# A new order of TensorE's work in an attention slot, with row-tiled subtraction of the maximum

**Profile.** One profiled execution on the slowest core, in us unless ns is written; L12 is line 12 of the kernel. 1 busy time (PEld: TensorE's weight loads), 2 busy tenths in 40 slices (PEclk: granted clock), 3 DMA queues, 4 the chain that ended last, 5 costly groups with the idle time before them and its releaser, 6 DMA issues.

```text
span 854.3 us, 13964 instructions
## 1 busy us (share of the span) xinstructions
PE 806.3 (94%) x4642; PEld 448.2 (52%) x4642; DVE 582.3 (68%) x1206; ACT 481.5 (56%) x651; POOL 201.7 (24%) x320
## 2 busy tenths in 40 slices
PE   3788998999999999999997999999999999999997
PEld 3655655565555556655553444444454445444443
DVE  6378877787877778786666666666666666666663
ACT  2244354656656565565546386666666666666664
POOL 5433443444344444441223100000000000000000
PEclk9989999999999999999999999999999999999999
DMA  9353723344453534435457322111122111111110
GB/s 326 150 197 150 253 62 128 101 141 128 125 150 103 160 116 136 121 107 157 161 172 253 97 93 62 63 50 47 57 61 61 61 61 61 61 61 48 46 62 37
DMA packets 48372, 95.87 MB, mean 112 GB/s; under 512 B 5455, under 2 KB 14671, under 8 KB 48327
## 3 DMA queue, kind: packets, MB, share of 16 engines
q1 hardware_dynamic: 46560, 92.20, 33.2%
q10 hardware_dynamic: 1767, 3.10, 1.1%
HBM read 68.00 MB, written 27.28 MB: 112 GB/s over the span
## 4 chain that ended last, share of the span: by engine, by line
PE 80%; DVE 10%; DMA 5%; issue 2%; ACT 1%; POOL 1%; SPq 1%; ACTq 0%
PE bank L739 13%; PE bank L741 13%; PE bank L763 13%; PE bank L668 12%; PE bank L602 10%; DVE part L1050 7%; PE bank L643 3%; PE bank L752 3%; DMA w_abs<-in_w_all 3%; PE bank L616 3%; PE bank L650 3%; PE bank L633 3%; DMA x_in<-in_x 2%; DVE w_sums L1115 1%; PE bank L620 1%
## 5 line engine op out<-in xcount | busy, mean ns | idle before, releaser
L739 PE MATMUL bank<-w_tern,xq_b 128*128 128x512 bf16 x512 | 195.0, 381 | 0.5 <-DVE hid L1190 0.5
L741 PE MATMUL bank<-w_tern,xq_b 128*128 128x512 bf16 x512 | 195.0, 381 | 0.0
L1190 DVE TENSOR_TENSOR hid<-bank,gate 128x512 f32<-128x512 f32 x128 | 88.5, 692 | 110.9 <-ACT gate L932 108.6
L932 ACT ACTIVATE gate<-bank,s_gu 128x512 f32<-128x512 f32 x128 | 87.6, 685 | 61.8 <-PE bank L741 57.6
L763 PE MATMUL bank<-w_tern,hid_t 128*128 128x512 bf16 x512 | 115.7, 379 | 2.0 <-ACT hid_t L946 1.4
L668 PE MATMUL bank<-wo_sb,att_t 128*128 128x512 f32 x256 | 116.6, 599 | 0.0
L939 ACT ACTIVATE hid<-hid,consts,hq 128x1024 f32<-128x1024 f32 x64 | 75.9, 1234 | 71.1 <-DVE hq L1207 71.1
L1193 DVE TENSOR_REDUCE hmax<-hid 128x1 f32<-128x512 f32 x128 | 87.8, 686 | 4.4
L1050 DVE TRANSPOSE_TENSOR_REDUCE part<-bank 128x16 f32<-128x512 f32 x128 | 80.3, 684 | 13.3 <-PE bank L620 13.3
L556 POOL TENSOR_TENSOR s_gu<-x_b,w_mean 128x2 f32<-128x2 f32 x32 | 6.3, 197 | 325.2 <-DMA x_b<-x_d 325.2
L763 PEld LDWEIGHTS bank<-w_tern,hid_t 128*128 128x128 bf16 x512 | 49.9, 98 | 62.3 <-issue 5.8
(11 more groups left out here) (106 smaller groups left out, 1279.6 us busy)
## 6 DMA issues: line engine op xcount, KB each, us to landing
w_abs<-in_w_all SPq DMA_DIRECT2D x24, 512.0 KB, 5.9
w_raw<-in_w_all SPq DMA_DIRECT2D x24, 512.0 KB, 5.0
x_d<-x SPq DMA_DIRECT2D x32, 256.5 KB, 3.0
x_b<-x_d SPq DMA_DIRECT2D x32, 256.5 KB, 2.7
x_in<-in_x SPq DMA_DIRECT2D x32, 256.0 KB, 4.2
x_res<-in_x SPq DMA_DIRECT2D x32, 256.0 KB, 3.9
out_y<-y_out SPq DMA_DIRECT2D x32, 256.0 KB, 2.0
w_d<-w_t SPq DMA_DIRECT2D x24, 256.0 KB, 5.2
```

The lines of the kernel that those rows point to most:

```text
L739: nc.tensor.matmul(gates[:], xq_b[:, four, c, :], w_tern[:, unit_place(u), c, :], start=(c == 0), stop=(c == KC - 1))
L741: mm_ = nc.tensor.matmul(ups[:], xq_b[:, four, c, :], w_tern[:, unit_place(FU + u), c, :], start=(c == 0), stop=(c == KC - 1))
L932: nc.scalar.activation(gate[:, u % 2, :], (where or GB[u % 2])[:], ACT.Silu, scale=s_gu[:, four, 0:1])\
L1190: nc.vector.tensor_tensor(hid[:, two, cols], (where or UB[u % 2])[:], gate[:, u % 2, :], ALU.mult)\
```

**Timings so far.**

| | before |
|---|---|
| time, median of 3 (range) | 856.5 us (855.02 to 858.27) |
| profiled execution, its span | 855.99 us, 854.3 us |
| PE, DVE, ACT, POOL busy | 806.3, 582.3, 481.5, 201.7 us |
| share of PE in the chain that ended last | 80% |
| mean granted TensorE clock | 0.988 |
| one slot in the middle (291.95 to 305.51), PE busy in it | 13.56 us, 13.28 us |
| the same slot, DVE and ACT busy | 10.45 us, 8.09 us |

**Computes.**

```python
x = x + attention(layernorm(x), ctx, ctx, mask)   # 8 x 512 queries, 8 x 120 keys, 16 heads of 32
x = x + ffn(layernorm(x))
# attention: q = (xn @ Wq + bq) / sqrt(32); k, v = ctx @ Wk + bk, ctx @ Wv + bv
#   scores = q @ k.T, masked; softmax over the keys; out = (attn @ v) @ Wo + bo
# ffn: quant(v) = round(v * 127 / max|v|) / (127 / max|v|), per row; weights ternary,
#   scaled by the mean of their absolute values
#   y = quant(silu(quant(x) @ w_gate) * (quant(x) @ w_up)) @ w_down
```

**Change tried.** On TensorE the output projection moves from the end of the slot to the place between the transposes of x and the transpose of the maxima, and works on the tile before the one it did (`s - 5`); its last quarter comes after the transpose of the maxima. The subtraction of the maximum comes ahead of the projection of q, and the projections of k and v go to the end. The subtraction uses 32 rows of the array for each head instead of 128; for this `part` holds the maxima of each head twice, and one VectorE instruction makes `mm` (the low part on half of the rows, the high part, negated, on the others). The lists of ScalarE, VectorE, GpSimd and the transfers are put in a matching order, and the work just after the slots moves with them. In the setup, `sign` takes the place of `head_a`.

```diff
-        part = sb("part", [P, HG * 16])
-        m_neg = sb("m_neg", [P, 32])
+        part = sb("part", [P, HG, 2, 16])
+        m_all = sb("m_all", [P, 32])
+        m_hi = sb("m_hi", [P, 32], F32R)
         mm = sb("mm", [P, 32], F32R)
         spread = sb("spread", [P, 16, 32], F32R)
-        pick = sb("pick", [P, HG, P], F32R)
+        pick = sb("pick", [P, P], F32R)
...
             def turn_max(s):
-                pe.wait_ge(part_out, s * HG + HG)
-                if s >= 7:
-                    pe.wait_ge(xq_out, s - 6)
-                nc.tensor.transpose(DEN[0:HG * 16, 0:P], part[:], ident[:]).then_inc(max_turned, 1)
+                pe.wait_ge(part_out, (s + 1) * (HG + 1))
+                if s >= 8:
+                    pe.wait_ge(xq_out, s - 7)
+                elif s == 0:
+                    pe.wait_ge(q_lo_out, 1)
+                nc.tensor.transpose(DEN[:, 0:P], part[:].rearrange("p h r j -> p (h r j)"), ident[:])\
+                    .then_inc(max_turned, 1)
 
             def take_max(s):
                 pe.wait_ge(spread_out, s + 1)
                 for hl in range(HG):
-                    nc.tensor.matmul(SC[hl][:], pick[:, hl, :], spread[:].rearrange("p j t -> p (j t)"),
-                                     start=False, stop=True, skip_group_check=True).then_inc(max_taken, 1)
+                    rows = slice(hl * DH, (hl + 1) * DH)
+                    nc.tensor.matmul(SC[hl][:], pick[rows, :], spread[rows].rearrange("p j t -> p (j t)"),
+                                     start=False, stop=True, skip_group_check=True,
+                                     tile_position=(hl * DH, 0)).then_inc(max_taken, 1)
...
                 if s + 1 < NS:
                     pe.wait_ge(m_out, s + 2)
                 else:
-                    pe.wait_ge(xq_out, s - 5)
+                    pe.wait_ge(xq_out, s - 6)
...
-            def project_o(t, where):
+            def project_o(t, where, chunks=range(G)):
                 b, j = t // TT, t % TT
                 if t == 0:
                     pe.wait_ge(wo_in, 16)
-                pe.wait_ge(att_out, b * G + G)
-                for m in range(G):
+                if 0 in chunks:
+                    pe.wait_ge(att_out, b * G + G)
+                for m in chunks:
                     mm_ = nc.tensor.matmul(where[:], att_t[:, b % 2, m, j * P:(j + 1) * P], wo_sb[:, m, :],
                                            start=(m == 0), stop=(m == G - 1))
-                mm_.then_inc(o_proj, 1)
+                if G - 1 in chunks:
+                    mm_.then_inc(o_proj, 1)
...
                     turn_x(s + 5, PJ)
+                if s >= 5:
+                    pe.wait_ge(v_out, min(s + 2, NS))
+                    if s == 31:
+                        pe.wait_ge(x1_out, 27)
+                    project_o(s - 5 if s < 31 else 27, OX, (0, 1, 2))
+                turn_max(s)
+                if s >= 5:
+                    project_o(s - 5 if s < 31 else 27, OX, (3,))
+                if s > 0:
+                    value_product(s - 1)
+                take_max(s)
+                if s + 1 < NS:
+                    if s + 5 < NS:
+                        pe.wait_ge(xn_lo_out, s + 6)
+                    project_q(s + 1, PJ)
+                if s >= 7:
+                    pe.wait_ge(den_step, (s - 1) * 3 + 1)
+                    turn_xq(s - 7)
                 if s + 2 < NS:
                     if s >= 5:
                         pe.wait_ge(x1_out, s - 4)
                     else:
-                        pe.wait_ge(v_out, s + 1)
+                        pe.wait_ge(v_out, s + 2)
                     project_kv(s + 2, OX)
-                if s >= 30:
-                    pe.wait_ge(x1_out, s - 4)
-                    project_o(s - 4, OX)
-                turn_max(s)
-                if s > 0:
-                    value_product(s - 1)
-                else:
-                    pe.wait_ge(v_out, 2)
-                if s + 1 < NS:
-                    if s + 5 < NS:
-                        pe.wait_ge(xn_lo_out, s + 6)
-                    project_q(s + 1, PJ)
-                take_max(s)
-                if s >= 6:
-                    pe.wait_ge(den_step, (s - 1) * 3 + 1)
-                    turn_xq(s - 6)
-                if 4 <= s < 30:
-                    pe.wait_ge(v_out, s + 3)
-                    project_o(s - 4, OX)
+                if s == 30:
+                    pe.wait_ge(x1_out, 26)
+                    project_o(26, OX)
...
-            turn_xq(26)
+            turn_xq(25)
             pe.wait_ge(gate_out, 1)
             project_o(28, PJ)
             pe.wait_ge(hid_out, 1)
+            pe.wait_ge(xq_out, 26)
+            turn_xq(26)
...
             def slot(s):
                 if s + 5 < NS:
                     turned_x(s + 5, PJ)
-                if s + 2 < NS:
-                    projected_k(s + 2, OX)
                 if 4 * s < CHUNKS:
                     sum_abs(4 * s + 1)
                     sum_abs(4 * s + 3)
+                if s >= 6:
+                    normalised(s - 6)
                 if 0 <= s - 8 < CHUNKS:
                     ternary(s - 8)
-                if s == 31:
-                    rounded(s - 6)
-                if s >= 5:
-                    normalised(s - 5)
+                exponentials(s)
                 if s + 1 < NS:
                     projected_q(s + 1, PJ)
-                exponentials(s)
-                if 6 <= s < 31:
-                    turned_xq(s - 6)
-                if 5 <= s < 30:
-                    rounded(s - 5)
+                if s >= 6:
+                    rounded(s - 6)
+                if s >= 7:
+                    turned_xq(s - 7)
+                if s + 2 < NS:
+                    projected_k(s + 2, OX)
...
             silu(Lin(0), 0, 0, PJ)
+            normalised(26)
+            normalised(27)
+            silu(Lin(0), 1, 0)
+            rounded(26)
+            silu(Lin(0), 2, 0)
             turned_xq(25)
-            normalised(27)
-            rounded(26)
-            silu(Lin(0), 1, 0)
-            silu(Lin(0), 2, 0)
...
-                    nc.vector.tensor_reduce(part[:, hl * 16:(hl + 1) * 16],
+                    nc.vector.tensor_reduce(part[:, hl, 0, :],
                                             SC[hl][:].rearrange("p (j r) -> p j r", r=32), AX_X, ALU.max,
                                             apply_transpose=True).then_inc(part_out, 1)
+                dve.wait_ge(part_out, s * (HG + 1) + HG)
+                nc.vector.tensor_copy(part[:, :, 1, :], part[:, :, 0, :]).then_inc(part_out, 1)
 
             def split_max(s):
-                rows = HG * 16
                 dve.wait_ge(max_turned, s + 1)
-                nc.vector.tensor_reduce(m_neg[0:rows, :], DEN[0:rows, 0:P].rearrange("p (q t) -> p t q", t=32),
+                nc.vector.tensor_reduce(m_all[:], DEN[:, 0:P].rearrange("p (q t) -> p t q", t=32),
                                         AX_X, ALU.max).then_inc(m_out, 1)
                 dve.wait_ge(m_out, s + 1)
+                nc.vector.tensor_copy(m_hi[:], m_all[:]).then_inc(m_hi_out, 1)
+                dve.wait_ge(m_hi_out, s + 1)
                 if s > 0:
                     dve.wait_ge(spread_out, s)
-                nc.vector.tensor_copy(mm[0:rows, :], m_neg[0:rows, :]).then_inc(m_hi_out, 1)
-                dve.wait_ge(m_hi_out, s + 1)
-                nc.vector.tensor_tensor(mm[rows:2 * rows, :], m_neg[0:rows, :], mm[0:rows, :].bitcast(F32),
-                                        ALU.subtract).then_inc(m_lo_out, 1)
+
+                nc.vector.scalar_tensor_tensor(out=mm[:], in0=m_all[:], scalar=is_low[:], in1=m_hi[:].bitcast(F32),
+                                               op0=ALU.mult, op1=ALU.subtract).then_inc(m_lo_out, 1)
...
-                if 5 <= s < 31:
-                    first_sum(s - 5, OX)
+                if s == 31:
+                    first_sum(26, OX)
                 maxima(s)
                 if s == 7:
 
@@ -1154,29 +1171,30 @@
                         .then_inc(w_step, 1)
                     dve.wait_ge(w_step, 2)
                     nc.vector.reciprocal(w_scale[:], w_mean[:]).then_inc(w_step, 1)
-                split_max(s)
                 if s + 5 < NS:
                     split_x(s + 5, PJ)
+                split_max(s)
+                if s >= 5:
+                    first_sum(s - 5 if s < 31 else 27, OX)
+                if 5 <= s < 31:
+                    norm2(s - 5)
+                if s == 31:
+                    norm2(26)
+                    norm2(27)
+                if s > 0:
+                    attention_out(s - 1)
+                if s >= 6:
+                    step_of(s - 6)
+                if s + 7 < NS:
+                    norm1(s + 7)
+                if s + 1 < NS:
+                    split_q(s + 1, PJ)
+                if 4 * s < CHUNKS:
+                    sum_abs(4 * s)
+                    sum_abs(4 * s + 2)
                 if s + 2 < NS:
```

(66 more changed lines are left out.)

**After the run.** Faster: a run takes 2.5% less time than it did.

| | before | after |
|---|---|---|
| time, median of 4 runs (range) | 857.38 us (855.02 to 858.69) | 837.41 us (835.10 to 838.79) |
| ratio after to before, 95% interval | | 0.9751 (0.9724 to 0.9778) |
| profiled execution, its span | 855.99 us, 854.3 us | 836.41 us, 834.7 us |
| PE, DVE, ACT, POOL busy | 806.3, 582.3, 481.5, 201.7 us | 781.6, 592.6, 479.9, 201.2 us |
| one middle slot | 13.56 us | 12.55 us |

What follows compares the result with a forecast made beforehand. TensorE was taken to set the time. From 856.5 us, minus 20 for the middle slots, plus 5 for the first six, minus 4 at the end of attention, gave 837 us, range 826 to 848.

Steps and rivals of the forecast that it cites:

- The main cause: Middle of the attention phase: TensorE is busy for all but 0.28 us of a 13.56 us slot, so shortening its list shortens the slot.
- A middle slot: Slot in mid-attention: from 13.56 to 12.65 us, 0.9 us less each, 20 us over about 22 slots.
- The row-tiled subtraction: Four subtractions of the maximum in each slot, on four row groups of 32: 1.09 us becomes 0.40 us, minus 0.69 us.
- The wait for the maxima: TensorE's 0.28 us before the transpose of the maxima goes, as three quarters of the output projection run beside VectorE's reductions.
- The first six slots: Start of attention, paced by weight-sum loads: exponentials (2.06 us) ahead of q's high half cost about 0.8 us each, 5 us lost.
- Behind the last slot: End of attention: the last sum of probabilities, which waited 4.40 us for an xq copy behind the first silu, gains some 4 us.
- The prediction's rival: VectorE's in-order list becomes longer than TensorE's slot: 13.9 us a slot, 866 us with 5 us lost early; chance of slower 0.04.

**Why the prediction was right.**

The forecast was 837 us (826 to 848), the measurement 837.41. The main cause stands as it was forecast: TensorE's own list sets the middle slots, and the change makes that list shorter. The slot fell from 13.56 to 12.55 us, and over 22 such slots that is 22.1 us; the other stages gave and took some microseconds each, 2.5 us lost in all, and 20 us are left. That TensorE's list sets the slot is shown by taking from it and adding to it: its timeline has no wait in the slot, and four products more, put beside their like, make the slot longer by their own 0.24 us. That the sum came out within half a microsecond is in part luck, as the terms show:

- **A middle slot, 0.9 us forecast, 1.00 us measured.** The sum was near, its two parts were not. The row-tiled subtraction was put at 0.69 us, the difference of two durations (1.09 and 0.40 us). With everything else of the change in place it gave 0.50 us (13.06 to 12.55 us). The work did fall by 0.70 us, from 0.93 to 0.23 us; but the subtractions now stand in row tiles (32 rows of the array for each product) between column-tiled products (32 columns each) and full-array ones, and that adds one change of the array's shape, 0.2 us. Four more row-tiled products, of zeros, show both numbers: beside the subtractions they cost 0.24 us a slot, between full-array work 0.65 us, 0.4 us more for two changes of shape. The Trainium skill's page "TensorEngine Tiling (Array Packing)" says, in Tiling Modes, under Key Properties, that a change of the tiling mode drains TensorE; it gives no figure. These runs agree in that a change costs time, some 0.2 us; that the cost is a drain, no run here shows.
- **The wait for the maxima, 0.28 us forecast.** The order alone gave 0.50 us a slot (13.56 to 13.06 us). The idle time in front of an instruction counts from a modelled end. From start to start the wait cost 0.44 us: 1.32 us from the products of v to the transpose of the maxima, and 0.88 us in a slot without the wait.
- **Neither half does it alone.** On the old order the row tiling gave 0.19 us a slot and 855.45 us in all (ratio 0.9967), because the copy of the maxima that it needs lengthened by 0.20 us the very wait that the new order hides, and because full-array work stood on both sides of the subtractions there (0.08 us in the products ahead of them). The order alone gave 849.40 us (0.9904).
- **The first six slots, 5 us lost forecast, 4.57 us measured: near by luck, since the reason given was wrong.** The prediction put the exponentials ahead of q's high half on ScalarE, paced by the loads, at 0.8 us a slot, a size for which it gave no working. With q's high half first again the kernel took 836.77 us (0.9766, 0.9724 to 0.9809), no gain; the exponentials stand in the chain of slot 5, and not in that of slots 1 to 4. What stands there are VectorE's two weight sums, 2.33 us ahead of the maxima, while TensorE, with no output projection to do yet, waits 3.4 us for these maxima and then runs at the lower granted clock (mean 0.80 over 30 to 100 us, 0.90 before). With the sums cut to 64 columns, slots 0 to 5 went from 84.75 to 77.79 us and the time to 830.70 us (0.9680, against 0.9751). The prediction read one early chain of the kernel before and carried it over; the new order had moved TensorE's wait from q's low half to the maxima. How much of the loss the sums account for is not shown, since they stood in the chain before as well and were not cut there; and 2.40 us of the 4.57 us are in slot 0, whose length differed by 1.5 us between two kernels with the same early work.
- **Two terms that were not in the sum.** Working one tile further behind moves one output projection from slot 4 to slot 30. Slots 30 and 31 took 1.96 us longer. It is also why the early loss is larger than it looks: slots 0 to 5 lost 4.57 us although they had 3.6 us less to do. And slot 7, in which TensorE waits 2.6 us for the mean of the weights, went from 15.83 to 17.28 us: the six products of the output projection that now stand close behind the wait took 4.44 us, in part at the lower granted clock, where a middle slot has 2.74 us. With them put ahead of the wait, in a kernel that also had two repairs of the early slots, the slot took 13.48 us and the kernel 3.35 us less than with the repairs alone.
- **Behind the last slot, 4 us gained forecast, 3.56 us measured.** The wait of 4.40 us fell to 1.02 us. Only 1.65 us of the gain come from the copy that now stands ahead of the silu, as shown by putting it behind the silu again; for the rest only an argument was given (GpSimd's scale for the silu comes earlier), and no run tried it.
- **The way to a slower kernel did not come.** The prediction's rival was VectorE's list becoming longer than TensorE's slot, at 866 us (its own terms give 865 us, or 869 us without the 4 us gained behind the last slot). TensorE's timeline of the slot shows no wait; VectorE finished the low half of q 0.37 us before TensorE used it (started at 282.39 us, 0.72 us long, the next scores at 283.48 us).

With two repairs together, the projections of k and v back beside the maxima and q's high half ahead of the exponentials, the early slots still take 81 to 83 us. There, cutting the sums changes nothing (83.19 us), and the chain goes through TensorE, the maxima and q's two halves, with every second slot in part at the lower granted clock. Sums moved or cut in the kernel after, together with the projection ahead of the wait in slot 7, were not run as one kernel; the fastest complete ones took 833.67 us (0.9695, 0.9674 to 0.9717) and, with the sums also moved, 833.43 us (0.9693, 0.9673 to 0.9713), which is no difference.

**What to carry to other kernels.**

Take what an instruction costs from start to start of its neighbours, not from its duration: durations of pipelined matmuls overlap by 0.1 to 0.2 us, which here hid a change of shape (0.2 us) and more than a third of a wait (0.28 against 0.44 us). Where a chain goes round through several engines, take one repair away and look which wait takes its place, before believing in its cause: here the early loss had two candidates, and in slots 1 to 4 the one that was forecast came into the chain only after the wait for the maxima was shortened. When work is moved one step later in a pipeline, look for it at both ends: the fill has a hole, and the drain an extra piece.

**What was not expected of the hardware.**

Going from full-array products to row-tiled ones and back cost TensorE about 0.2 us each way, and it showed in three places at once: in the group itself (0.43 us instead of 0.23) and in both neighbours (0.1 us each). With half-precision transposes behind the group the two changes together cost 0.28 us instead of 0.42.

After waits of 1.6 to 3.4 us TensorE often ran for a while at the lower of its two granted levels: eight products took 1.69 us instead of 0.88. It was so behind each wait of 3.4 us in the kernel after, but only in every second slot with waits of 1.6 us, and not behind a wait of 2.36 us in slot 7 of the kernel before (granted clock 1.00 from 131 to 137 us). One wait of 2.6 us in slot 7 was worth 3.8 us for that reason: the six products behind it took 4.44 us, and 2.82 us once they stood in its place (17.26 to 13.48 us for the slot).
